# Moving the operand buffers of a TensorE-bound attention kernel to other distances in SBUF

## What was changed

The buffers of x, x1, t, v and A get a pad behind each of their copies, and gaps of other sizes stand between the tiles. No instruction is added, and each copy is still 512 contiguous float32 elements per partition. Sizes are in elements of 4 bytes.

```diff
+        def buffers(name, n, pad):
+            tile = sb(name, [P, n, DT * S + pad], F32R)
+            return tile[:, :, 0:DT * S].rearrange("p n (t s) -> p n t s", t=DT)
...
-        gap_ahead_of_wv = sb("gap_ahead_of_wv", [P, 80])
+        gap_ahead_of_wv = sb("gap_ahead_of_wv", [P, 104])
         wv_h = sb("wv_h", [P, DT, VS], F32R)
         wv_l = sb("wv_l", [P, DT, VS], F32R)
-        gap_behind_wv = sb("gap_behind_wv", [P, 64])
...
         x_col = sb("x_col", [P, NX, DT, S])
-        x_h = sb("x_h", [P, 2, DT, S], F32R)
-        x_l = sb("x_l", [P, 2, DT, S], F32R)
-        x1_h = sb("x1_h", [P, 2, DT, S], F32R)
-        x1_l = sb("x1_l", [P, 2, DT, S], F32R)
-        gap_ahead_of_t = sb("gap_ahead_of_t", [P, 88])
-        t_h = sb("t_h", [P, 2, DT, S], F32R)
-        t_l = sb("t_l", [P, 2, DT, S], F32R)
-        gap_behind_t = sb("gap_behind_t", [P, 40])
-        v_h = sb("v_h", [P, NV, ST, D], F32R)
-        v_l = sb("v_l", [P, NV, ST, D], F32R)
+        gap_ahead_of_x = sb("gap_ahead_of_x", [P, 16])
+        x_h = buffers("x_h", 2, 48)
+        gap_behind_xh = sb("gap_behind_xh", [P, 32])
+        x_l = buffers("x_l", 2, 48)
+        gap_behind_xl = sb("gap_behind_xl", [P, 32 + 120])
+        x1_h = buffers("x1_h", 2, 48)
+        gap_behind_x1h = sb("gap_behind_x1h", [P, 32])
+        x1_l = buffers("x1_l", 2, 48)
+        gap_behind_x1l = sb("gap_behind_x1l", [P, 32 + 56])
+        t_h = buffers("t_h", 2, 8)
+        gap_behind_th = sb("gap_behind_th", [P, 112])
+        t_l = buffers("t_l", 2, 8)
+        gap_behind_tl = sb("gap_behind_tl", [P, 112])
+        v_h = buffers("v_h", NV, 8)
+        gap_behind_vh = sb("gap_behind_vh", [P, 96])
+        v_l = buffers("v_l", NV, 8)
...
-        a_h = sb("a_h", [P, 2, ST, S], F32R)
-        a_l = sb("a_l", [P, 2, ST, S], F32R)
+        gap_ahead_of_a = sb("gap_ahead_of_a", [P, 96])
+        a_h = buffers("a_h", 2, 72)
+        gap_behind_ah = sb("gap_behind_ah", [P, 112])
+        a_l = buffers("a_l", 2, 72)
```

## The program it belongs to

```python
# x: (32, 256, 256), cond: (32, 256)
u  = gelu(cond @ W_proj + b_proj)
x1 = x + (u @ W_u)[:, None, :] + x @ W_e
# second layer, with X1 = cond, X2 = x1, X = concat(X1 broadcast, X2)
Q2, K2 = X2 @ Wq2 + bq2, X2 @ Wk2 + bk2
V  = X @ Wv + bv
A  = softmax(Q2 @ K2.T / 16) - alpha * softmax(Q1 @ K1.T / 16)   # Q1, K1 from cond: equal rows
out = x1 + A @ V
```

## Baseline

| what | before |
|---|---|
| time, median of 3 (lowest to highest) | 248.85 us (248.45 to 253.37) |
| profiled execution: its time, its span | 249.08 us, 246.7 us |
| granted TensorE clock, mean over the span | 1.000 |
| PE busy, DVE busy, ACT busy, POOL busy | 241.3, 162.8, 155.6, 119.3 us |
| matmuls, weight loads | 2003, 2003 |

### One profiled run, no edit

One profiled execution on the slowest core, in us unless ns is written; L12 is line 12 of the kernel. 1 busy time (PEld: TensorE's weight loads), 2 busy tenths in 40 slices (PEclk: granted clock), 3 DMA queues, 4 the chain that ended last, 5 costly groups with the idle time before them and its releaser, 6 DMA issues.

```text
span 246.7 us, 5498 instructions
## 1 busy us (share of the span) xinstructions
PE 241.3 (98%) x2003; PEld 239.3 (97%) x2003; DVE 162.8 (66%) x385; ACT 155.6 (63%) x400; POOL 119.3 (48%) x102
## 2 busy tenths in 40 slices
PE   7999999999999999999999999999999999999994
PEld 6899999999999999999999999999999999999994
DVE  2266777766676677666667766676677666666664
ACT  4545566667766566677666667766666677665673
POOL 2471466555446665544566644445665444462220
PEclk9999999999999999999999999999999999999999
DMA  6900434355542554555453454553544455433204
GB/s 208 370 26 0 132 103 161 125 168 172 150 149 77 170 165 151 172 170 170 128 168 97 159 155 151 171 149 116 157 155 143 146 163 172 129 127 118 98 28 144
DMA packets 32714, 35.26 MB, mean 143 GB/s; under 512 B 4016, under 2 KB 19632, under 8 KB 32688
## 3 DMA queue, kind: packets, MB, share of 16 engines
q1 hardware_dynamic: 32256, 34.75, 44.5%
q10 hardware_dynamic: 432, 0.17, 0.3%
HBM read 18.65 MB, written 16.25 MB: 141 GB/s over the span
## 4 chain that ended last, share of the span: by engine, by line
PE 96%; DMA 1%; DVE 1%; issue 0%; DVEq 0%; SPq 0%
PE o_ps L284 37%; PE v_ps L284 19%; PE s_ps L284 19%; PE t_ps L284 18%; PE o_ps L278 1%; DMA we_in<-in_we_rows 1%; PE v_ps L407 1%; PE s_ps L278 1%; DVE w_l L636 0%; PE v_ps L362 0%; DVE x_l L629 0%; DVE w_h L626 0%; DVE o_sb L751 0%; PE t_ps L352 0%; DVE we_in L631 0%
## 5 line engine op out<-in xcount | busy, mean ns | idle before, releaser
L251 POOL TENSOR_TENSOR a_l<-a_keys,a_h 128x512 fp32r<-128x512 f32 x30 | 38.7, 1289 | 101.6 <-ACT a_h L494 101.6
L499 ACT ACTIVATE e_nat<-s_ps,exp_bias 128x256 f32<-128x256 f32 x64 | 29.8, 470 | 66.9 <-DVE exp_bias L609 66.9
L263 POOL TENSOR_TENSOR x_h<-x_col,zeros 128x512 fp32r<-128x512 f32 x31 | 40.1, 1292 | 14.2 <-DMA x_col<-in_x_columns 7.4
L595 DVE STREAM_TRANSPOSE a_blocks<-a_cut 128x512 f32<-128x512 f32 x30 | 21.3, 712 | 34.9 <-ACT a_cut L509 34.9
L265 POOL TENSOR_TENSOR x_l<-x_col,x_h 128x512 fp32r<-128x512 f32 x31 | 40.4, 1304 | 2.4
L509 ACT ACTIVATE a_cut<-e_nat,neg_alpha_p,r_den 128x256 f32<-128x256 f32 x60 | 32.8, 594 | 7.1 <-DVE r_den L613 7.1
L575 DVE SCALAR_TENSOR_TENSOR x_l<-o_ps,rT,x_h 128x256 fp32r<-128x256 f32 x64 | 28.0, 480 | 13.5 <-ACT x_h L479 13.5
L582 DVE SCALAR_TENSOR_TENSOR t_l<-t_ps,h0T,t_h 128x256 fp32r<-128x256 f32 x64 | 28.1, 480 | 2.0 <-ACT t_h L485 1.8
L479 ACT ACTIVATE x_h<-o_ps,rT 128x256 fp32r<-128x256 f32 x64 | 26.9, 472 | 3.2 <-PE o_ps L284 1.4
L485 ACT ACTIVATE t_h<-t_ps,h0T 128x256 fp32r<-128x256 f32 x64 | 26.1, 457 | 1.4 <-PE t_ps L284 1.4
L284 PE MATMUL v_ps<-wv_h,x_h 128*128 128x258 f32 x128 | 26.2, 286 | 0.2
(11 more groups left out here) (104 smaller groups left out, 516.4 us busy)
## 6 DMA issues: line engine op xcount, KB each, us to landing
x_col<-in_x_columns SPq DMA_DIRECT2D x32, 256.0 KB, 3.1
out<-o_sb SPq DMA_DIRECT2D x31, 256.0 KB, 3.4
a_dram<-a_blocks SPq DMA_DIRECT2D x30, 256.0 KB, 2.2
a_keys<-a_dram SPq DMA_DIRECT2D x120, 64.0 KB, 2.0
wv_in<-in_wv_rows SPq DMA_DIRECT2D x2, 256.0 KB, 5.9
wk2T_in<-in_wk_columns SPq DMA_DIRECT2D x1, 257.0 KB, 4.9
we_in<-in_we_rows SPq DMA_DIRECT2D x1, 256.0 KB, 3.3
wp_in<-in_wp_rows SPq DMA_DIRECT2D x1, 256.0 KB, 3.5
```

The lines of the kernel that those rows point to most:

```text
L251: nc.gpsimd.tensor_tensor(a_l[:, i % 2].rearrange("p k (s b j) -> p (k s) b j", s=ST, b=QB), keys_of(i), a_h[:, i % 2].bitcast(F32).rearra ...
L263: nc.gpsimd.tensor_tensor(x_h[:, j % 2], x_col[:, j % NX], zeros[:], ALU.add).then_inc(xh_done, 1)
L499: last = activation(e_nat[:, s, :], s_ps[:, s, :], ACT.Exp, bias=exp_bias[:, s:s + 1], accum_out=den[:, s:s + 1])
```

## Forecast, written ahead of the run

The prediction took TensorE, busy for 98% of the span, as the bound. Against a possible 1.6 us gain it took a small part of a possible 3.2 us loss, giving 249.5 us, range 246.5 to 256.5 us.

## Timing with the edit

About level: a run takes 0.22% more time than it did.

The changed kernel takes 249.03 us (median of 20, 248.72 to 250.62) against 248.56 us before, measured beside it: a ratio of 1.0022, 95% interval 1.0014 to 1.0030. That is slower by about half a microsecond, clear of noise and far inside 2%. The profiled span grew from 246.714 to 247.183 us.

What follows compares the result with a forecast made beforehand.

Steps and rivals of the forecast that it cites:

- TensorE sets the end, and only addresses can act: Whole kernel: TensorE is busy for 98% of the span; the change adds no instruction, byte or wait.
- The ceiling, 11.7 ns per product: TensorE's product starts: 118.3 ns apart against 106.7 ns of streaming; over 60 products and 32 batches 22 us at most.
- The spread of 2.5 ns between kinds does not follow the distance: Products at 117.5 against 120 ns: both times occur at 192 B, so no change was expected in most kinds.
- No net change to speak of: Whole kernel: a small part of a 3.2 us loss, 249.5 us; within 2% with chance 0.66.
- 1.6 us of gains in the values and the mix: The 20 slower products of a batch, values and A_h by v, fall to 117.5 ns, giving back 1.6 us.
- 3.2 us of losses in the rest: The other 40 products of a batch rise to 120 ns, costing 3.2 us.
- The way to a slower end: Weight loads and streams collide, half the products pay another 11.7 ns: 11 us, giving 260 us; slower by over 2%: 0.26.

## Review

### Why the prediction was right, and where its reasons were not

The prediction was 249.5 us, within 2% with a chance of 0.66; measured were 249.03 us, 0.22% above before. The bottom line was right; one step behind it was wrong, and that the time came out so near was in part luck.

**TensorE sets the end, and only addresses can act.** Right. TensorE is busy for 98% of the span before and after, with the same 2003 products, and the whole half microsecond is in the spacing of their starts: 7.115 us per batch in the mean of four, against 7.100.

**The ceiling, 11.7 ns per product over the 106.7 ns that the prediction gave to 256 columns.** It held as a bound, but was far from reach: in no run here did the next product start less than 112 ns after one of 256 columns. With the other engines at rest, the settled products took between 113.3 and 120 ns at all distances tried, so at least 6.6 of the 11.7 ns never went away.

**The spread of 2.5 ns between kinds does not follow the distance, so most kinds will not change.** This step failed. The distance is the address of the streamed tile less that of the weight tile. The step set the mix (A by v) at 192 B before, where the other kinds have 160 B (modulo 512 B). In the built kernel the tiles of the mix are 160 B apart too, so the argument compared a distance with itself. What it saw, 117.5 and 120 ns at one distance, goes with the two rhythms (repeating sequences of times from start to start) that 160 B was seen with when products ran alone, 117.4 ns in one run and 118.7 ns in another. The distance does act. In a run of the products alone, with only the streamed tile moved, the mean time went through 119.5, 118.0, 118.0, 119.6, 118.7, 117.4, 113.7 and 118.0 ns at 0 to 224 B, and repeated that at 256 to 480 B. After the change every kind moved, by -11.8 (scores), -5.5 (mix), +12.5 (queries), +9.8 (values) and +10.0 ns (rows) for its 12 products.

**No net change to speak of.** Right, but by cancellation. This is the main cause of the measured outcome: the change deals the kinds out over the whole range of distances, which gives and takes time between TensorE's own product starts; the five terms above add up to +15 ns per batch, 0.46 us from the third batch to the thirtieth, against 0.47 us by the spans. The prediction had weighed 1.6 us of gains in the values and the mix against 3.2 us of losses in the rest; but the values lost and the scores gained, so that the sum came out near is luck. The distances that the change gives to the five kinds, even and odd, average 117.5 ns in the run of the products alone, and 160 B, where every kind was before, had 117.4 ns there: a spread of that sort had little to win or lose, though no kind can be told from that table (below). That TensorE makes this by itself, and not by contention with other engines, was shown by doing the changed kernel's batches again at its end: with VectorE, ScalarE, GpSimd idle and the DMA share 0.00 they repeated the same four times, 7.141, 7.072, 7.128 and 7.119 us.

**The way to a slower end, half of the products paying 11.7 ns more.** It was too large by far. The worst settled time in those runs is 120 ns, 2.6 ns above the 117.4 of 160 B; 2.6 ns on half of the 1920 products would be 2.5 us, which would still be within 2%.

**Why the fast distance could not simply be taken.** The scores of odd batches ran at 113 to 114 ns at 448 B after the change, and a theory that the distance alone decides gave 240 us for all kinds there. The kernel with all kinds at 448 B took 248.58 us, ratio 0.9981 (0.9963 to 0.9999): its scores, mix and queries settled into the other rhythm of that distance, 117 to 119 ns. After the change itself the values of odd batches stood at 192 B, the same modulo 256 B, and took 1448 and 1470 ns for 12, no less than before. With the t tiles alone moved to 448 B the kernel took 248.40 us, ratio 0.9983 (0.9971 to 0.9995): the scores rose by 8 ns per batch, while the mix behind them, not moved, fell by 19 ns. With the products alone at 192 B (the same modulo 256 B), series of 24 ran at 113.3 and at 117.8 ns in turn; neither the place (the address of the pair of tiles) nor the output tile alone decides which, since one place of the weight tile, and one output tile, were each seen with both; the two together are not excluded there. At 32 B the same tiles and the same output tile gave two different rhythms in two runs, so what ran before has a part. By what rule the entry picks the rhythm stays open.

The Trainium skill, "TensorE: Matmul & The Clock Gate", section "Step-by-step: what each phase is for", says that the weight load and the stream have read ports of their own, and that loading the next weights takes no read bandwidth from the running product. The trace agrees that the loads overlap (weight loads busy for 240.5 us beside products busy for 242.3 us), but not that they are free of each other: with only the distance of the two tiles changed, products took 113.3 to 120 ns. The measurement decides. Where the two meet was not shown.

### What to carry to other kernels

When TensorE is the bound and full, read the starts of its products to the nanosecond: a span, a busy share or a stretch of 7.10 us hides shifts of several ns per product that cancel. A placement that is good for one kind of product in one sequence need not be good in another, so the result of a placement is the sum over the whole sequence and has to be measured there; the table of a product repeated alone did not carry over, since the same distance came with another rhythm. Take addresses from the built program before arguing from them.

### What the runs showed of the hardware

- Time from start to start of 128x128 products with 256 streamed columns, at the granted clock of 1.00: 113.3 to 120 ns settled, by the distance of streamed tile and weight tile modulo 256 B and by what ran before. It settles within eight products into a sequence of one to eight values that repeats to within 1 ns.
- One distance can settle into two sequences: 113.3 or 117.8 ns at 192 B, 117.4 or 118.7 ns at 160 B, and 116.7 or 117.8 ns at 32 B, there with the very same tiles and output tile.
- Where one kind of product follows another, one product can pay more: 134 ns for the first of the queries, and 130 ns for the first of the rows, in one batch of each four after the change.
- Six turns of four batches, 7.128, 7.119, 7.141 and 7.072 us, never deviated by more than 1 ns, with 3.8 to 4.9 us of work per batch on each of VectorE, ScalarE and GpSimd; done again with these idle, the same four came back.
